# Octet scores of a fused attention and FFN layer: K interleaved by 4 octets instead of 8, Q in natural token order read in runs of 4 bytes

## Chip, core and metric

The kernel runs on one core of one Trainium2 chip. The metric is device time in microseconds (us) from one launch to its end. Engines are named as the profile names them: PE (matmul; PEld is its weight load), DVE, ACT, POOL, and SP, which issues the DMAs.

## What is computed

The input x has 8 x 1024 tokens of 512 numbers in float32. Attention here is within one token, between its 16 heads of 32 numbers; tokens do not see each other.

```
xn  = layernorm(x)
q, k, v = split(xn @ W_qkv + b_qkv)            # each (tokens, 16 heads, 32)
q = q / sqrt(32);  k = softmax(k, over the 32)
attn = einsum("thd,tgd->thg", q, k)            # 16 x 16 for each token
out  = einsum("thg,tgd->thd", attn, v)
h = gelu(rmsnorm(xn) @ ternary(w_up).T)        # 2048 wide
y = rmsnorm(h) @ ternary(w_down).T
result = x + out + y
```

## The kernel before

**Groups and tiles.** The 8192 tokens go in 16 groups of 512; a group is 4 tiles of 128 tokens. The first and the last group are written out, the 14 between are a hardware loop. After a launch part that prepares the weights (some 65 us), each group runs the same order of work, written out by hand for each engine; semaphores join the engines, and each engine executes its own list strictly in order.

**PE's order in a group.** Stages n = 0 to 3: K projection of tile n (L328), up-projection piece 4n (L345), Q projection, up piece 4n+1, V projection, up pieces 4n+2 and 4n+3. Between them `attend` slips in attention work of earlier tiles: transposes of K and Q of tile n-1 (`turn_qk`, L357), score quarters of tile n-2 (`scores`, L370) and weighted sums of tile n-3 (`weigh`, L381). After stage 3 comes the down-projection (`down`, L398: 4 tiles of 8 pieces), and a table `fill` slips the remaining attention work between its pieces: the score quarters of tiles 2 and 3, their weighted sums, and the turning of the next group's x (`turn_x`, L315). This second part is called the down part below. A score quarter is written (tile, quarter), so that (2,1) is the second quarter of tile 2.

**Octets.** A tile has 16 octets of 8 tokens. For an octet n, 16 heads x 8 tokens of K make 128 columns, and so do those of Q; one matmul of 128 x 128 gives all their products, of which only those within a token are kept. The contraction has 128 rows: high and low halves of K against high and low halves of Q. A quarter is 4 octets: four matmuls into one PSUM bank `sc`. There is one such bank, so each quarter waits (`af_ready`) until DVE's `mask` (L660) has multiplied the quarter before it by the constant `blocks` out of PSUM. Then ACT (`att_hi`, L916) and POOL (`att_lo`, L1089) split the masked scores into high and low halves, and `weigh` multiplies them with V.

**How K and Q get into place.** `turn_qk` transposes them on PE against a permutation matrix `order` into PSUM tiles `tp[0]` (K) and `tp[1]` (Q), ACT copies each into `rows` (`qk_out`, L872) while it regroups heads and tokens, and SP sends `rows` by DMA to `KT` and `QT` (`spread_k` at L251, 4 DMAs; `spread_q` at L260 to L262, 6 DMAs), since heads must change partitions. In `KT` and `QT` the 8 octets of a half tile are interleaved: consecutive columns of one octet lie 8 elements of 2 bytes apart, that is 16 bytes, both for the stationary operand (K) and for the moving operand (Q).

```
k_oct, q_oct = (t[:, i % 2].rearrange("p (i c l) -> p i l c", i=2, l=8)[:, j // 2] for t in (KT, QT))
for m in range(4):
    last = pe.matmul(sc[:, m], k_oct[:, 4 * (j % 2) + m], q_oct[:, 4 * (j % 2) + m], start=True, stop=True)
```

**DVE's order in a group.** In stage n: `k_first` (evict K at L618, its maximum and difference), mask quarter 0 of tile n-2, `k_sum` (L635 to L639), mask quarter 1, `q_first`, `h_parts` (L671, L673), mask quarter 2, `h_squares` (L680), `v_first` with two transposes (L650, L652), mask quarter 3, `h_parts`, `h_squares`. In the down part it masks tiles 2 and 3, adds residuals (L693), does the next group's layernorm and the final sums (L714). ACT's list in a stage alternates with DVE's: the exponential of K (L894), the gelus (L879), the casts of K, Q, V and of the masked scores.

Of the kernel before, what the change touches and what calls it, by code (L numbers as in the profile page):

```python
# [23 lines left out]
ALU = mybir.AluOpType  # L24
# [3 lines left out]
F16 = mybir.dt.float16  # L28
U32 = mybir.dt.uint32

P = 128
HEADS = 16
# [27 lines left out]
def layer_kernel(nc, x, w_qkv, b_qkv, w_up, w_down, out):  # L60
# [10 lines left out]
    PAIRS = FC // 2  # L71
    PAIRED = HEADS // 2
    OCT = P // 8
    assert C == 512 and D == 32 and FC == 16 and CC == 4

    x_groups = x.rearrange("a b c -> (a b) c").rearrange("(s i p) c -> s p i c", i=TILES, p=P)
# [2 lines left out]
    with ExitStack() as ctx:  # L79
        def sb(name, shape, dt):  # L80
            return ctx.enter_context(nc.sbuf_tensor(name, shape, dt))
# [4 lines left out]
        def sem(name):  # L86
# [6 lines left out]
        bias = sb("bias", [P, 3, C], F32)  # L93
        ident = sb("ident", [P, P], F16)
        minus_ident = sb("minus_ident", [P, P], F16)
        order = sb("order", [P, P], F16)
        ident32 = sb("ident32", [P, P], F32)
        blocks = sb("blocks", [P, P], F32)
        parity = sb("parity", [P, 2], F32)
# [40 lines left out]
        KT, QT, V16, af, a_hi, a_lo = (work[n] for n in ("KT", "QT", "V16", "af", "a_hi", "a_lo"))  # L140
        kr, qr, vr, v1, o0, o1, o2, K16, Q16, rows = (
            work[n] for n in ("kr", "qr", "vr", "v1", "o0", "o1", "o2", "K16", "Q16", "rows"))
# [5 lines left out]
        def part16(t, part):  # L148
# [6 lines left out]
        tp = [psum(f"tp{n}", [P, 2 * GT], F16) for n in range(2)]  # L155
        sc = psum("sc", [P, 4, P], F32)
# [24 lines left out]
        consts_made = sem("consts_made")  # L181
        max_done = sem("max_done")
        up_sum_done, dn_sum_done = sem("up_sum_done"), sem("dn_sum_done")
        consts_step, pre_thr = sem("consts_step"), sem("pre_thr")
# [21 lines left out]
        qk_turned, rows_out = sem("qk_turned"), sem("rows_out")  # L206

        kT_in, qT_in = [sem(f"kT_in{r}") for r in range(2)], [sem(f"qT_in{r}") for r in range(2)]
        sc_done, af_ready, ahi_ready, alo_ready, av_done = (
            sem("sc_done"), sem("af_ready"), sem("ahi_ready"), sem("alo_ready"), sem("av_done"))  # L210
# [11 lines left out]
        def wait_if_any(engine, semaphore, value):  # L222

            if not isinstance(value, int) or value > 0:
                engine.wait_ge(semaphore, value)
# [4 lines left out]
        @block.sync  # L230
        def _(sp):
            sp.dma_start(x_next[:], x_groups[0]).then_inc(x_loaded, 16)
            sp.dma_start(bias_rows[:], b_qkv.rearrange("(p n) -> p n", p=P)).then_inc(bias_rows_in, 16)
            for c in range(CC):
                sp.dma_start(pre["wqkv"][:, c], w_qkv[c * P:(c + 1) * P, :]).then_inc(wqkv_in[c], 16)
            sp.dma_start(bias[:].rearrange("p a b -> p (a b)"),
                         b_qkv.rearrange("(a n) -> a n", a=1).partition_broadcast(P)).then_inc(bias_in, 16)
            for c in range(4):
                sp.dma_start(pre["wup"][:, 4 * c:4 * c + 4],
                             w_up.rearrange("(f p) c -> p f c", p=P)[:, 4 * c:4 * c + 4]).then_inc(wup_in[c], 16)  # L240
            for c in range(CC):
                sp.dma_start(pre["wdn"][:, c], w_down[c * P:(c + 1) * P, :]).then_inc(wdn_in[c], 16)

            def spread_k(s, i):

                sp.wait_ge(rows_out, 8 * s + 2 * i + 1)
                src = rows[:, 0].rearrange("p (x n) -> p x n", x=8)
                dst = KT[:, i % 2].rearrange("p (x a n) -> p a x n", x=8, a=2)
                for a in range(2):
                    for row in (0, 2 * D):  # L250
                        sp.dma_start(dst[row:row + 2 * D, a], src[2 * D * a:2 * D * (a + 1)]).then_inc(kT_in[i % 2], 16)  # L251

            def spread_q(s, i):

                sp.wait_ge(rows_out, 8 * s + 2 * i + 2)
                src = rows[:, 1].rearrange("p (x n) -> p x n", x=8)
                dst = QT[:, i % 2].rearrange("p (x a n) -> p a x n", x=8, a=2)
                for a in range(2):
                    at = 2 * D * a
                    sp.dma_start(dst[0:2 * D, a], src[at:at + 2 * D]).then_inc(qT_in[i % 2], 16)  # L260
                    sp.dma_start(dst[2 * D:3 * D, a], src[at + D:at + 2 * D]).then_inc(qT_in[i % 2], 16)
                    sp.dma_start(dst[3 * D:4 * D, a], src[at:at + D]).then_inc(qT_in[i % 2], 16)  # L262

            def group(s, more):
                spread_k(s, 0)
                spread_q(s, 0)
                if more:
                    sp.wait_ge(res_ready, 4 * s + 4)
                    sp.wait_ge(xf_ready, 4 * s + 4)
                    sp.dma_start(x_next[:], x_groups[s + 1]).then_inc(x_loaded, 16)  # L270
                for i in range(1, TILES):
                    spread_k(s, i)
                    spread_q(s, i)
                for i in range(TILES):
                    sp.wait_ge(final_ready, 4 * s + i + 1)
                    sp.dma_start(out_tiles[s, i], xres[:, i]).then_inc(stored, 16)

            group(0, True)
            with sp.Fori(1, GROUPS - 1) as s:
                group(s, True)  # L280
            group(GROUPS - 1, False)
            sp.wait_ge(stored, 64 * GROUPS)
# [3 lines left out]
        def _(pe):  # L286
# [62 lines left out]
            def turn_qk(s, i, j):  # L349

                n = 2 * i + j
                pe.wait_ge((klo_ready, qlo_ready)[j], 4 * s + i + 1)
                if n >= 2:
                    pe.wait_ge(rows_out, 8 * s + n - 1)
                for m in range(PAIRED):
                    src = (K16, Q16)[j][:, m].rearrange("p a n -> p (a n)")
                    last = pe.transpose(tp[j][:, m * P:(m + 1) * P], src, order[:])  # L357
                last.then_inc(qk_turned, 1)

            def scores(s, i, j):  # L360

                n = 4 * i + j
                if j == 0:
                    pe.wait_ge(kT_in[i % 2], 128 * s + 64 * (i // 2) + 64)
                    pe.wait_ge(qT_in[i % 2], 192 * s + 96 * (i // 2) + 96)
                wait_if_any(pe, af_ready, 16 * s + n)

                k_oct, q_oct = (t[:, i % 2].rearrange("p (i c l) -> p i l c", i=2, l=8)[:, j // 2] for t in (KT, QT))
                for m in range(4):
                    last = pe.matmul(sc[:, m], k_oct[:, 4 * (j % 2) + m], q_oct[:, 4 * (j % 2) + m], start=True, stop=True)  # L370
                last.then_inc(sc_done, 1)

            def weigh(s, i, j):
# [85 lines left out]
                        if more and (i, g) in turned:  # L459
                            turn_x(s + 1, turned[i, g])  # L460

            pe.wait_ge(consts_made, 7)
            for i in range(TILES):
                turn_x(0, i, first=True)
            pe.wait_ge(xT_ready, TILES)
# [16 lines left out]
        def _(dve):  # L482
            def own_token():

                dve.wait_ge(consts_made, 7)
                dve.tensor_reduce(parity[:], ident32[:].rearrange("p (a u) -> p u a", u=2), AX.X,
                                  ALU.add).then_inc(blocks_ready, 1)
                dve.wait_ge(blocks_ready, 1)
                b3 = blocks[:].rearrange("p (a u) -> p a u", u=2)
                dve.tensor_tensor(b3, b3, parity[:].unsqueeze(1).broadcast_to([P, P // 2, 2]),  # L490
                                  ALU.mult).then_inc(blocks_ready, 1)
                dve.wait_ge(blocks_ready, 2)
# [322 lines left out]
        def _(act):  # L815
# [49 lines left out]
            def qk_out(s, i, j):  # L865
                if j == 0:
                    wait_if_any(act, sc_done, 16 * s + 4 * max(i - 1, 0))
                act.wait_ge(qk_turned, 8 * s + 2 * i + j + 1)

                tiles = 2 * s + (i - 1) // 2 + 1  # L870
                wait_if_any(act, (kT_in, qT_in)[j][(i - 1) % 2], (64, 96)[j] * tiles)
                act.copy(rows[:, j].rearrange("p (x m t) -> p x m t", x=8, m=PAIRED),  # L872
                         tp[j][:].rearrange("p (m x t) -> p x m t", x=8, m=PAIRED)).then_inc(rows_out, 1)

            def gelu(s, f):
                p = f // 2
# [138 lines left out]
        def _(pool):  # L1015
            def prepare():
                pool.memset(ident32[:], 1.0).then_inc(consts_step, 1)
                pool.memset(ident[:], 1.0).then_inc(consts_step, 1)
                pool.memset(order[:], 1.0).then_inc(consts_step, 1)
                pool.memset(minus_ident[:], -1.0).then_inc(consts_step, 1)  # L1020
                pool.memset(blocks[:], 1.0 / K_SCALE).then_inc(consts_step, 1)
                pool.memset(half[:], 0.5).then_inc(consts_made, 1)
# [4 lines left out]
                                   pattern=[[-1, P]], channel_multiplier=1).then_inc(consts_made, 1)  # L1027
                pool.affine_select(out=minus_ident[:], in_=minus_ident[:], compare_op=ALU.is_equal, fill=0.0, base=0,
                                   pattern=[[-1, P]], channel_multiplier=1).then_inc(consts_made, 1)
                for i in range(2):  # L1030
                    o3 = order[:, 64 * i:64 * i + 64].rearrange("p (q u l) -> p q u l", q=4, u=2)
                    pool.affine_select(out=o3, in_=o3, compare_op=ALU.is_equal, fill=0.0, base=-16 * i,
                                       pattern=[[-32, 4], [-1, 2], [-2, 8]],
                                       channel_multiplier=1).then_inc(consts_made, 1)
                b3 = blocks[:].rearrange("p (a b) -> p a b", b=32)

# [4 lines left out]
                                   pattern=[[32, 4], [0, 32]],  # L1041
# [149 lines left out]
```

## Time and profile before

| | |
|---|---|
| three timed runs | 1847.12, 1847.9, 1848.06 us (median 1847.9) |
| profiled execution, span from first to last instruction | 1846.1 us, that is 1.8 us under the median of the timed runs |
| busy share of the span | PE 98%, DVE 77%, ACT 59%, POOL 54% |
| granted PE clock, mean over the span | 1.000 (the 2.4 GHz level) |
| one group in the steady state | 111.25 us |

The span is that of one profiled execution. A busy PE is not PE at its peak: a matmul's duration in the rows includes its way through the array, and several overlap, so what a matmul costs the order of work is read from the distance between starts.

### The profile page before, as it was taken

Reading aid. Unit: us, or ns where it says so; the run is one execution under the profiler, and the core shown is the slowest. Engines: PE = TensorE matmul, PEld = TensorE weight load, DVE = VectorE, ACT = ScalarE, POOL = GpSimd, SP = SyncE. Lnnn points to the kernel's source line nnn. Section 1 sums busy time; section 2 is a strip of 40 time slices with the busy share of each in tenths; the row PEclk is TensorE's granted clock in tenths of the full one; section 3 lists DMA queues with packets and bytes.
Section 4 is the critical chain, followed back from the end, with each engine's and each line's share of the span. In section 5 each row is a group of like instructions: output and inputs, shape, how many; then the busy total and the mean of one; then the engine's idle time right before and its main releaser. Section 6 shows DMA issues by size and latency. Waiting matters only on the chain.

```text
span 1846.1 us, 32768 instructions
## 1 busy us (share of the span) xinstructions
PE 1800.1 (98%) x11328; PEld 947.7 (51%) x11328; DVE 1413.6 (77%) x2018; ACT 1088.4 (59%) x1520; POOL 997.5 (54%) x868
## 2 busy tenths in 40 slices
PE   1999999999999999999999999999999999999999
PEld 0555454555545555454555545555454554545554
DVE  7787786868868687786868878687786868868675
ACT  4774656647465574755647465574655746566573
POOL 2165573745737365573645737456473654737455
PEclk9999999999999999999999999999999999999999
DMA  7021221303122131222203122131221313122021
GB/s 290 17 76 47 69 58 57 68 23 80 50 66 57 30 80 45 68 51 58 68 27 80 51 63 57 33 81 45 68 51 41 77 35 79 46 68 57 24 67 47
DMA packets 293630, 113.43 MB, mean 61 GB/s; under 512 B 274016, under 2 KB 274016, under 8 KB 293088
## 3 DMA queue, kind: packets, MB, share of 16 engines
q1 hardware_dynamic: 293600, 113.04, 22.9%
q8 instruction: 18, 0.29, 0.1%
q14 instruction: 12, 0.10, 0.0%
HBM read 29.10 MB, written 16.78 MB: 25 GB/s over the span
## 4 chain that ended last, share of the span: by engine, by line
PE 94%; DVE 3%; issue 2%; ACT 1%; DMA 0%; POOL 0%; DVEq 0%; ACTq 0%; POOLq 0%
PE proj L328 26%; PE ud L398 24%; PE ud L345 23%; PE sc L370 13%; PE ov L381 3%; PE tp L357 3%; PE tp L315 2%; DVE region L671 0%; PE ud L408 0%; DVE region L680 0%; PE tp L302 0%; DVE region L618 0%; DMA x_next<-in_L_attn_x_dram 0%; ACT region L879 0%; ACT wdT L843 0%
## 5 line engine op out<-in xcount | busy, mean ns | idle before, releaser
L328 PE MATMUL proj<-wq,xT 128*128 128x512 f16 x2304 | 531.7, 380 | 20.5 <-issue 20.5
L398 PE MATMUL ud<-wdT,region 128*128 128x512 f16 x2048 | 501.1, 380 | 0.0
L345 PE MATMUL ud<-xT,wuT 128*128 128x512 f16 x2048 | 480.0, 379 | 2.0 <-ACT region L879 2.0
L1089 POOL TENSOR_TENSOR region<-region 128x512 f16<-128x512 f32 x256 | 325.6, 1277 | 122.7 <-ACT region L916 122.1
L328 PEld LDWEIGHTS proj<-wq,xT 128*128 128x128 f16 x2304 | 225.8, 99 | 288.6 <-issue 23.5
L345 PEld LDWEIGHTS ud<-xT,wuT 128*128 128x128 f16 x2048 | 198.1, 99 | 219.2 <-ACT region L879 3.8
L916 ACT CAST region<-region 128x512 f16<-128x512 f32 x256 | 159.2, 622 | 248.2 <-DVE region L660 248.2
L398 PEld LDWEIGHTS ud<-wdT,region 128*128 128x128 f16 x2048 | 192.0, 100 | 186.0
L370 PE MATMUL sc<-region 128*128 128x128 f16 x1024 | 281.6, 410 | 2.3 <-DVE region L660 2.1
L1100 POOL TENSOR_TENSOR region<-region 128x512 f32<-128x512 f32 x112 | 143.0, 1276 | 234.5 <-DVE region L680 234.5
L671 DVE TENSOR_SCALAR region<-region 128x1024 f16<-128x1024 f32 x128 | 134.8, 1053 | 167.7 <-ACT region L879 167.7
L660 DVE TENSOR_TENSOR region<-sc,blocks 128x512 f32<-128x512 f32 x256 | 172.7, 674 | 62.7 <-PE sc L370 60.3
L673 DVE SCALAR_TENSOR_TENSOR region<-region 128x1024 f16<-128x1024 f32 x128 | 210.6, 1646 | 4.4
L1069 POOL TENSOR_TENSOR region<-region,kinv 128x512 f32<-128x512 f32 x64 | 67.1, 1049 | 257.4 <-DVE kinv L639 257.4
L370 PEld LDWEIGHTS sc<-region 128*128 128x128 f16 x1024 | 139.7, 148 | 88.8 <-DVE region L660 23.3
L879 ACT ACTIVATE region<-ud 128x512 f32<-128x512 f32 x256 | 153.0, 598 | 21.9 <-PE ud L345 19.1
L618 DVE SCALAR_TENSOR_TENSOR region<-proj,ln,bias 128x512 f32<-128x512 f32 x192 | 141.5, 737 | 31.3 <-PE proj L328 31.3
L872 ACT COPY region<-tp 128x1024 f16<-128x1024 f16 x128 | 128.7, 1005 | 36.3 <-PE tp L357 36.3
L885 ACT ACTIVATE region<-region 128x1024 f32<-128x1024 f32 x128 | 136.1, 1064 | 7.9
L381 PEld LDWEIGHTS ov<-region 128*128 128x128 f16 x2048 | 94.0, 98 | 56.7
L680 DVE TENSOR_TENSOR region<-region 128x512 f32<-128x512 f32 x128 | 118.0, 922 | 0.0
L894 ACT ACTIVATE region<-region 128x512 f32<-128x512 f32 x64 | 40.5, 633 | 129.4 <-DVE region L629 129.4
(127 smaller groups left out, 2114.1 us busy)
## 6 DMA issues: line engine op xcount, KB each, us to landing
region<-region SPq DMA_DIRECT2D x384, 128.0 KB, 2.9
x_next<-in_L_attn_x_dram SPq DMA_DIRECT2D x16, 1024.0 KB, 5.3
region<-region SPq DMA_DIRECT2D x256, 64.0 KB, 2.3
out_dram<-region SPq DMA_DIRECT2D x64, 256.0 KB, 2.0
region<-in_L_ffn_w_up_dram SPq DMA_DIRECT2D x4, 1024.0 KB, 15.4
region<-in_L_ffn_w_down_dram SPq DMA_DIRECT2D x4, 1024.0 KB, 15.0
region<-in_L_attn_W_qkv_dram SPq DMA_DIRECT2D x4, 768.0 KB, 8.4
bias<-in_L_attn_b_qkv_dram SPq DMA_DIRECT2D x1, 768.0 KB, 11.7
```

The source lines that it names most:

```text
L328: last = pe.matmul(proj[n % 2][:], xT[:, part, c, i * P:(i + 1) * P], wq16[:, wpart, c, col * C:(col + 1) * C], start=(k == 0), stop=(k == ...
L345: last = pe.matmul(ud[f % 2][:], wuT[:, c, f * P:(f + 1) * P], xT[:, part, c, :], start=(c == 0 and part == 0), stop=(c == CC - 1 and part ...
L370: last = pe.matmul(sc[:, m], k_oct[:, 4 * (j % 2) + m], q_oct[:, 4 * (j % 2) + m], start=True, stop=True)
L381: last = pe.matmul(ov[:, n % 8], a[:, n], V16[:, i, :, n * D:(n + 1) * D], start=(k == 0), stop=(k == 1))
L398: last = pe.matmul(ud[i % 2][:], hT[:, part, f, i * P:(i + 1) * P], wdT[:, f, :], start=(f == 0 and part == 0), stop=(f == FC - 1 and part ...
L618: dve.scalar_tensor_tensor(out=dst, in0=proj[n % 2][:], scalar=gain[:, i:i + 1], in1=bias[:, col], op0=ALU.mult, op1=ALU.add).then_inc(pro ...
L660: dve.tensor_tensor(af[:, j % 2].rearrange("p (m n) -> p m n", m=4), sc[:], blocks[:].unsqueeze(1).broadcast_to([P, 4, P]), ALU.mult).then ...
L673: dve.scalar_tensor_tensor(out=dst[1], in0=hp, scalar=H_SCALE, in1=dst[0], op0=ALU.mult, op1=ALU.subtract).then_inc(hlo_ready, 1)
L879: act.activation(hf[:, p % 2, (f % 2) * GT:(f % 2 + 1) * GT], ud[f % 2][:], ACT.Gelu, scale=1.0 / X_SCALE).then_inc(gelu_done, 1)
L916: act.copy(a_hi[:, 4 * j:4 * j + 4].rearrange("p a b -> p (a b)"), af[:, j % 2]).then_inc(ahi_ready, 1)
L1089: pool.tensor_tensor(a_lo[:, 4 * j:4 * j + 4].rearrange("p a b -> p (a b)"), af[:, j % 2], a_hi[:, 4 * j:4 * j + 4].rearrange("p a b -> p ...
L1100: pool.tensor_tensor(hacc, hpart[:, 0] if p == 1 else hacc, hpart[:, p % 2], ALU.add).then_inc(hacc_ready, 1)
```

## The change

K's octets are interleaved by 4 instead of 8, so that consecutive columns of an octet lie 8 bytes apart. Q is not permuted at all: its transpose uses the identity, its copy into `rows` is a plain one, its DMAs move whole runs of 2,048 bytes (1,024 tokens-by-heads) instead of runs of 256, and the moving operand reads an octet as 64 runs of two elements (4 bytes), each run 256 bytes after the last within a quarter of the tokens. K's DMA runs become 128 bytes instead of 256. An octet now holds tokens 32q + 2n + u. Two more calls that build the permutation run on POOL at launch, and the waits on them count to 9 instead of 7. The diff, cut to its core:

```
+    K_LANES = 4
+    K_SETS = OCT // K_LANES
...
-        order = sb("order", [P, P], F16)
+        k_order = sb("k_order", [P, P], F16)
...
             def spread_k(s, i):
-                src = rows[:, 0].rearrange("p (x n) -> p x n", x=8)
-                dst = KT[:, i % 2].rearrange("p (x a n) -> p a x n", x=8, a=2)
+                src = rows[:, 0].rearrange("p (x n) -> p x n", x=4 * K_SETS)
+                dst = KT[:, i % 2].rearrange("p (x a n) -> p a x n", x=4 * K_SETS, a=2)
...
             def spread_q(s, i):
-                src = rows[:, 1].rearrange("p (x n) -> p x n", x=8)
-                dst = QT[:, i % 2].rearrange("p (x a n) -> p a x n", x=8, a=2)
+                src = rows[:, 1]
+                dst = QT[:, i % 2].rearrange("p (a n) -> p a n", a=2)
...
             def turn_qk(s, i, j):
-                    last = pe.transpose(tp[j][:, m * P:(m + 1) * P], src, order[:])
+                    last = pe.transpose(tp[j][:, m * P:(m + 1) * P], src, (k_order, ident)[j][:])
...
             def scores(s, i, j):
-                k_oct, q_oct = (t[:, i % 2].rearrange("p (i c l) -> p i l c", i=2, l=8)[:, j // 2] for t in (KT, QT))
+                k_oct = KT[:, i % 2].rearrange("p (i c l) -> p i l c", i=K_SETS, l=K_LANES)
+                q_oct = QT[:, i % 2].rearrange("p (g q n u) -> p n q g u", g=HEADS, q=4, n=OCT)
                 for m in range(4):
-                    last = pe.matmul(sc[:, m], k_oct[:, 4 * (j % 2) + m], q_oct[:, 4 * (j % 2) + m], start=True, stop=True)
+                    n = 4 * j + m
+                    last = pe.matmul(sc[:, m], k_oct[:, n // K_LANES, n % K_LANES], q_oct[:, n], start=True, stop=True)
...
-            pe.wait_ge(consts_made, 7)
+            pe.wait_ge(consts_made, 9)
...
             def qk_out(s, i, j):
-                act.copy(rows[:, j].rearrange("p (x m t) -> p x m t", x=8, m=PAIRED),
-                         tp[j][:].rearrange("p (m x t) -> p x m t", x=8, m=PAIRED)).then_inc(rows_out, 1)
+                if j == 0:
+                    act.copy(rows[:, 0].rearrange("p (x m t) -> p x m t", x=4 * K_SETS, m=PAIRED),
+                             tp[0][:].rearrange("p (m x t) -> p x m t", x=4 * K_SETS, m=PAIRED)).then_inc(rows_out, 1)
+                else:
+                    act.copy(rows[:, 1], tp[1][:]).then_inc(rows_out, 1)
...
-                for i in range(2):
-                    o3 = order[:, 64 * i:64 * i + 64].rearrange("p (q u l) -> p q u l", q=4, u=2)
-                    pool.affine_select(out=o3, in_=o3, compare_op=ALU.is_equal, fill=0.0, base=-16 * i,
-                                       pattern=[[-32, 4], [-1, 2], [-2, 8]],
+                o3 = k_order[:].rearrange("p (i q u l) -> p i q u l", i=K_SETS, q=4, u=2)
+                for i in range(K_SETS):
+                    pool.affine_select(out=o3[:, i], in_=o3[:, i], compare_op=ALU.is_equal, fill=0.0,
+                                       base=-2 * K_LANES * i, pattern=[[-32, 4], [-1, 2], [-2, K_LANES]],
                                        channel_multiplier=1).then_inc(consts_made, 1)
```

## Rows read from the trace of the kernel before

**Rows 1.** Page: busy time by engine; the chain that ended last, by line.
```profile
PE 1800.1 (98%) x11328; PEld 947.7 (51%) x11328; DVE 1413.6 (77%) x2018; ACT 1088.4 (59%) x1520; POOL 997.5 (54%) x868
...
PE proj L328 26%; PE ud L398 24%; PE ud L345 23%; PE sc L370 13%; PE ov L381 3%; PE tp L357 3%; PE tp L315 2%; DVE region L671 0%; PE ud L408 0%; DVE region L680 0%; PE tp L302 0%; DVE region L618 0%; DMA x_next<-in_L_attn_x_dram 0%; ACT region L879 0%; ACT wdT L843 0%
```

**Rows 2.** Busy time of one whole group, the sum over its stretches.
```profile
sum 111.25, PE 111.25 PEld 58.23 DVE 85.76 ACT 65.94 POOL 61.97; mean PE 15.89 PEld 8.32 DVE 12.25 ACT 9.42 POOL 8.85
```

**Rows 3.** Groups by form: busy us, mean ns of one; idle time before.
```profile
L370 PE MATMUL sc<-region 128*128 128x128 f16 x1024 | 281.6, 410 | 2.3 <-DVE region L660 2.1
...
L357 PE MATMUL tp<-order,region 128*128 128x128 f16 x1024 | 79.0, 220 | 0.0
```

**Rows 4.** PE's timeline around (1,1): start, us, instruction.
```profile
902.02 1.10 PE L370 MATMUL sc<-region 128*128 128x128 f16 x4
902.95 0.63 PE L357 MATMUL tp<-order,region 128*128 128x128 f16 x8
903.41 1.89 PE L345 MATMUL ud<-xT,wuT 128*128 128x512 f16 x8
```

**Rows 5.** Waits of DVE from 862.8 to 919.7: us in total, times, longest.
```profile
DVE region L671 <- ACT region L879: 7.7, 5, 2.0
DVE ksum L635 <- ACT region L894: 0.7, 1, 0.7
```

**Rows 6.** Waits of ACT in the same stretch.
```profile
ACT region L894 <- DVE region L629: 4.1, 3, 1.9
...
ACT region L872 <- PE tp L357: 2.0, 2, 1.4
ACT region L910 <- PE ov L381: 0.9, 1, 0.9
```

**Rows 7.** DVE's timeline: mask of (2,0); the next group's first K eviction.
```profile
919.04 0.68 DVE L660 TENSOR_TENSOR region<-sc,blocks 128x512 f32<-128x512 f32 x1
...
957.23 0.75 DVE L618 SCALAR_TENSOR_TENSOR region<-proj,ln,bias 128x512 f32<-128x512 f32 x1 [1.84 <-PE proj L328]
```

**Rows 8.** PE's timeline: (2,1), (3,0), (3,3), the next group's first projection.
```profile
920.11 1.11 PE L370 MATMUL sc<-region 128*128 128x128 f16 x4
...
929.15 1.08 PE L370 MATMUL sc<-region 128*128 128x128 f16 x4
...
937.84 1.09 PE L370 MATMUL sc<-region 128*128 128x128 f16 x4
...
954.43 2.75 PE L328 MATMUL proj<-wq,xT 128*128 128x512 f16 x12
```

**Rows 9.** Waits of DVE from 919.7 to 939.7.
```profile
DVE region L660 <- PE sc L370: 3.4, 4, 1.4
```

**Rows 10.** DVE's timeline: the masks of (3,2) and (3,3).
```profile
936.89 0.68 DVE L660 TENSOR_TENSOR region<-sc,blocks 128x512 f32<-128x512 f32 x1
938.96 0.69 DVE L660 TENSOR_TENSOR region<-sc,blocks 128x512 f32<-128x512 f32 x1 [1.39 <-PE sc L370]
```

**Rows 11.** Groups by form: ACT's copies out of PSUM.
```profile
L872 ACT COPY region<-tp 128x1024 f16<-128x1024 f16 x128 | 128.7, 1005 | 36.3 <-PE tp L357 36.3
...
L856 ACT COPY xT<-tp 128x1024 f16<-128x1024 f16 x64 | 64.8, 1013 | 83.5 <-PE tp L315 83.5
```

**Rows 12.** DMA queue: packets, MB, share of 16 engines.
```profile
q1 hardware_dynamic: 293600, 113.04, 22.9%
```

**Rows 13.** SP's timeline: issue of tile 3's four K DMAs.
```profile
916.60 2.71 SPq L251 DMA_DIRECT2D region<-region  x4
```

**Rows 14.** K's DMAs (L251): time from issue to landing.
```profile
DMA to landing us min/median/max: 2.6/3.0/3.8
```

**Rows 15.** POOL at launch: the wait after its constants are built.
```profile
9.76 1.67 POOL L1052 TENSOR_TENSOR root<-var,half 128x8 f32<-128x8 f32 x1 [5.88 <-DVE var L586]
```

**Rows 16.** DVE's timeline: one L673 fast, one slow.
```profile
870.82 1.23 DVE L673 SCALAR_TENSOR_TENSOR region<-region 128x1024 f16<-128x1024 f32 x1
...
896.17 2.06 DVE L673 SCALAR_TENSOR_TENSOR region<-region 128x1024 f16<-128x1024 f32 x1
```

More of the change, by code:

```diff
@@ L356, in turn_qk @@
                     src = (K16, Q16)[j][:, m].rearrange("p a n -> p (a n)")
-                    last = pe.transpose(tp[j][:, m * P:(m + 1) * P], src, order[:])
+                    last = pe.transpose(tp[j][:, m * P:(m + 1) * P], src, (k_order, ident)[j][:])
                 last.then_inc(qk_turned, 1)
             def scores(s, i, j):
-                n = 4 * i + j
                 if j == 0:
@@ L365, in scores @@
                     pe.wait_ge(qT_in[i % 2], 192 * s + 96 * (i // 2) + 96)
-                wait_if_any(pe, af_ready, 16 * s + n)
-                k_oct, q_oct = (t[:, i % 2].rearrange("p (i c l) -> p i l c", i=2, l=8)[:, j // 2] for t in (KT, QT))
+                wait_if_any(pe, af_ready, 16 * s + 4 * i + j)
+                k_oct = KT[:, i % 2].rearrange("p (i c l) -> p i l c", i=K_SETS, l=K_LANES)
+                q_oct = QT[:, i % 2].rearrange("p (g q n u) -> p n q g u", g=HEADS, q=4, n=OCT)
                 for m in range(4):
-                    last = pe.matmul(sc[:, m], k_oct[:, 4 * (j % 2) + m], q_oct[:, 4 * (j % 2) + m], start=True, stop=True)
+                    n = 4 * j + m
+                    last = pe.matmul(sc[:, m], k_oct[:, n // K_LANES, n % K_LANES], q_oct[:, n], start=True, stop=True)
                 last.then_inc(sc_done, 1)
@@ L483, in own_token @@
             def own_token():
-                dve.wait_ge(consts_made, 7)
+                dve.wait_ge(consts_made, 9)
                 dve.tensor_reduce(parity[:], ident32[:].rearrange("p (a u) -> p u a", u=2), AX.X,
@@ L1018, in prepare @@
                 pool.memset(ident[:], 1.0).then_inc(consts_step, 1)
-                pool.memset(order[:], 1.0).then_inc(consts_step, 1)
+                pool.memset(k_order[:], 1.0).then_inc(consts_step, 1)
                 pool.memset(minus_ident[:], -1.0).then_inc(consts_step, 1)
```

## Prediction

> **What bounds the kernel now.** I read the busy shares and the chain of waits first. PE is busy 98% of the span, and the chain that ended last runs almost wholly over PE's lines, 13% of it over the score matmuls that the change touches [rows 1]. By that view alone, whatever the score matmuls lose is won. So I next asked the stretch table of one steady group: PE 111.25 of 111.25 us, DVE 85.76, ACT 65.94, POOL 61.97 [rows 2]. There are 16 groups, and nothing but PE looks full. The reader should distrust this, because an engine that waits for partners in turn can be a bound at 77%. So the third view is the list of waits of DVE and ACT over the part of the group from the eviction of K in stage 1 to the first mask in the down part (862.8 to 919.7). In these 57 us DVE waits 8.4 us, always for ACT, never for PE [rows 5]. ACT waits there for DVE, and for PE only at two places: 2.0 us before the copies of turned K and Q, 0.9 us before a copy of weighted sums [rows 6]. After them ACT goes on to wait for DVE, before the exponential of K for one (4.1 us in three waits [rows 6]), so PE's lateness at these places isn't passed on. DVE and ACT hand work to each other in a ring (K evicted, exponential, gelus, squares, V turned, gelu) that PE's pace doesn't touch, and the ring is as long as PE's own list.
>
> **The price of the edit on PE.** A quarter at 902.02 is followed by the next instruction at 902.95, and by the one after at 903.41 [rows 4]. So four score matmuls hold PE 0.93 us and eight transposes 0.46 us: 230 ns against 57 ns for a matmul of the same 128 columns (mean durations 410 and 220 ns [rows 3]). The transposes read a contiguous moving operand; the scores read both operands at a step of 16 bytes. A column read by itself thus costs 230/128 = 1.8 ns against 0.45 ns.
>
> After the change Q comes in 64 pairs, and K at 8 bytes. No row shows such a read. The bounds from rows: no gain (230 ns), where a jump of 256 bytes costs per pair twice what a step of 16 costs per element; the contiguous price (57 ns); and on the dear side 410 ns, a matmul's own duration if none overlapped. 
>
> The row contradicts a rule of the Trainium skill here. "SBUF — State Buffer", section "Door 1: The DMA port swizzle", says that bf16 may stride by 8 elements (16 bytes) at full bandwidth; here that step costs 230 ns instead of 57, so the rule's view, that there is nothing to gain, is kept only as a rival. "Advanced Engine Details and Errata", section "SBUF Cachelines", asks for two hits on a 16-byte line for full speed; by it pairs would run at the contiguous price, a quarter would lose 0.70 us, and the sum below would give 1800 instead of 1804.
>
> **What PE can use of it.** Over 256 quarters 0.47 us are 120 us. But each quarter waits for the mask of the one before it.
> - The first nine quarters, (0,0) to (2,0). DVE's ring starts when PE's first K projection of the group is done (DVE waits 1.84 us for it [rows 7]): at 957.23 - 111.25 = 845.98. It reaches the mask of (2,0) at 919.04 [rows 7], 73.06 us later, without scores on its way. That mask ends at 919.72; PE starts (2,1) at 920.11 [rows 8]. So PE, however fast, comes to (2,1) only 0.39 us sooner. The rest of these nine savings, 9 x 0.47 - 0.39 = 3.8 us, becomes waiting of PE for masks.
> - The last seven quarters, (2,1) to (3,3). PE goes from 920.11 to the group's end at 954.43 [rows 8], and with 7 x 0.47 = 3.3 us less it would give 0.39 + 3.3 = 3.7 us a group. What is late next is DVE again. From 919.7 to 939.7 it waits 3.4 us for scores in all [rows 9], of which 1.4 us lie before the last mask, (3,3) [rows 10]. So the mask of (3,2), which ends at 936.89 + 0.68 = 937.57, can come at most 2.0 us sooner, and PE's (3,3), now at 937.84 [rows 8], at most 2.0 + 0.27 = 2.3 us sooner. Adding the last quarter's own 0.47 us: at most 2.75 us a group. With the contiguous price it is 2.3 + 0.70 = 3.0; with only half the saving (0.23 us a quarter) 0.39 + 7 x 0.23 = 2.0.
> - What follows (3,3) moves with it: its mask had 1.4 us of waiting, and weighted sums and the turned x depend on DVE, ACT and POOL work that shifts alike. I take 2.7 us a group for 15 groups and 3.6 us for the last, which has no next layernorm in DVE's list: 15 x 2.7 + 3.6 = 44 us.
>
> **Edits at little or no cost.** ACT's copy of K gets runs of 8 elements instead of 16, Q's gets one plain run. The copy with runs of 16 takes 1005 ns, the one of x with runs of 128 takes 1013 ns [rows 11]: run length doesn't matter, so nothing. At the far end, K's copy twice as long, 1 us a tile falls into the waits before the exponential, of 4.1 us in three tiles [rows 6]. Were that cover gone, it would cost 64 us. The transposes have contiguous permutation matrices before and after.
>
> SP's list keeps its four K and six Q DMAs, in the same order; they issue 0.68 us apart [rows 13]. K's packets double to 4 x 1024 a tile, Q's fall to an eighth. The mean packet holds an engine 0.229 x 16 x 1846.1 / 293600 = 23 ns [rows 1, 12]. K of a tile then takes 4096 / 16 x 23 ns = 5.9 us instead of 2.9; less than half of that if a packet half as long is cheaper. Tile 3 is the tight one: issue ends at 916.60 + 2.71 = 919.31 [rows 13], landing about 3.0 us later [rows 14], at 922.3, with dearer packets at 925.3. Quarter (3,0) starts at 929.15 [rows 8], or some 927 with PE ahead; Q's six DMAs follow in the queue, shorter than before. It is hidden, by 2 us. No output or x transfer is moved. Two more permutation calls on POOL come at launch, where POOL waits 5.88 us for DVE afterwards [rows 15]; two more of a fraction of a microsecond each go into that wait. Nothing.
>
> **Sum.** 1846.1 - 44 = 1802 us of span; with the 1.8 us by which the median of the timed runs exceeds that span, 1804. What the measurement can tell from no change is some 0.2%, 3.7 us.
>
> **Rivals.**
> - *The price doesn't fall.* Fetches 256 bytes apart cost twice as much each as those 16 apart, or what slows the matmul isn't the step. For it: no row shows pairs. Against: contiguous reads are four times faster on the same array. 1848 us. 7%.
> - *Pairs are dearer than single steps* (the other sign). Place: the moving read of the score matmuls, should scattered runs keep PE from overlapping them. It decides from 230 ns on, because PE is full. At 300 ns a quarter takes 0.28 us more, 256 x 0.28 = 72: 1920. At 410 ns 184 more: 2032. Against it: even at a step of 16 bytes the matmuls overlap, 230 ns from start to start at 410 ns of duration [rows 3, 4]. 7%.
> - *New collisions in the down part.* DVE's L673 takes 1.23 us or 2.06 us [rows 16], the latter where POOL works at the same time. If masks that come sooner meet POOL's subtractions two or three times a group, 0.8 us each, 2.7 us shrink to 0.5 or so: 1838. For it: DVE is the tight engine there; against: POOL's work is released by the same masks and shifts with them. 8%.
> - *PE alone bounds*, as the chain of waits says: 1846.1 - 120 + 1.8 = 1728. It needs DVE's ring to shorten by 3.8 us a group, and nothing in it waits for PE. 3%.
>
> **Chances and range.** The forecast has 75% (price anywhere from 57 to some 170 ns, since the sum hardly depends on it: 1800 to 1814). Its own range, with half a microsecond a group either way, is 1792 to 1816. The range of 8 in 10 reaches to the collisions, 1786 to 1834, and leaves out no change, slower, and PE alone. Faster by over 0.2%: 75 + 8 + 3 = 86%; within 0.2%: 7%; slower: 7%.
>
> **What would show it.** Right: distance between starts of score matmuls about 115 ns; a group of about 108.5 us; PE idle before scores, ended by DVE's mask, up from about nothing to some (120 - 44)/16 = 4.8 us a group, mostly before (0,1), (0,3), (1,1), (1,3) and (2,1); DVE 78% busy. DVE's waits for scores in the down part nearly gone up to (3,2). Wrong: the ring from first K eviction to the mask of (2,0) shorter than 73 us (something in it did wait for PE); L370 still 400 ns; waits of (3,0) for a DMA, if K's packets cost more than twice 23 ns.

## The result, and the profile after

The changed kernel takes 1808.03 us (median of 4 runs, 1807.42 to 1808.16), the kernel before 1847.98 us: a ratio of 0.9783, 95% interval 0.9769 to 0.9797. The profiled execution has a span of 1806.4 us, 39.7 less than before; a group lasts 108.85 us instead of 111.25.

The page first: busy time by engine, and the chain that ended last, by engine and by line. They answer to [rows 1].

```profile
PE 1692.5 (94%) x11328; PEld 906.2 (50%) x11328; DVE 1406.5 (78%) x2018; ACT 1084.4 (60%) x1520; POOL 995.7 (55%) x870
...
issue 27%; POOL 27%; PE 19%; DVE 19%; ACT 7%; POOLq 0%; DMA 0%; DVEq 0%; ACTq 0%
POOL region L1095 10%; PE ud L401 8%; PE proj L330 5%; DVE region L674 5%; POOL region L1106 4%; POOL region L1090 4%; DVE region L683 4%; PE ud L347 3%; ACT region L885 3%; DVE region L621 3%; POOL region L1080 2%; POOL region L1084 2%; POOL region L1071 2%; POOL xs L1066 1%; DVE region L653 1%
```

PE lost 108 us of busy time and the span only 40. The chain, which ran over PE almost alone, now wanders over all engines, 27% of it "issue", time for which the view has no cause. It suggests that PE alone no longer bounds; what does is read from the waits. Groups by form and by weight load, against [rows 3]; the idle time before a score matmul is now an item of its own:

```profile
L373 PE MATMUL sc<-region 128*128 128x128 f16 x1024 | 158.7, 289 | 64.8 <-DVE region L663 64.8
...
L373 PEld LDWEIGHTS sc<-region 128*128 128x128 f16 x1024 | 98.9, 117 | 133.0 <-DVE region L663 108.5
```

PE's timeline in one group: start, us, instruction, in brackets the idle time before and what ended it. First (0,0) and what follows it, then the quarters that waited, (3,3), the weighted sum (3,2) with the piece before it, and the next group's first projection. The row of (2,1) answers to 920.11 in [rows 8].

```profile
861.27 0.62 PE L373 MATMUL sc<-region 128*128 128x128 f16 x4
861.71 2.77 PE L330 MATMUL proj<-wq,xT 128*128 128x512 f16 x12
864.93 0.63 PE L373 MATMUL sc<-region 128*128 128x128 f16 x4 [0.45 <-DVE region L663]
...
873.40 0.62 PE L373 MATMUL sc<-region 128*128 128x128 f16 x4 [0.88 <-DVE region L663]
...
884.66 0.63 PE L373 MATMUL sc<-region 128*128 128x128 f16 x4 [0.40 <-DVE region L663]
...
893.12 0.63 PE L373 MATMUL sc<-region 128*128 128x128 f16 x4 [0.66 <-DVE region L663]
...
902.82 0.62 PE L373 MATMUL sc<-region 128*128 128x128 f16 x4 [0.98 <-DVE region L663]
...
918.51 0.63 PE L373 MATMUL sc<-region 128*128 128x128 f16 x4 [0.54 <-DVE region L663]
...
923.34 1.89 PE L401 MATMUL ud<-wdT,region 128*128 128x512 f16 x8
925.53 0.39 PE L384 MATMUL ov<-region 128*128 128x64 f16 x8 [0.29 <-ACT region L916]
...
935.11 2.75 PE L330 MATMUL proj<-wq,xT 128*128 128x512 f16 x12
```

A quarter holds PE 861.71 - 861.27 = 0.44 us, 110 ns a matmul, instead of 0.93. The time that it lost turns into waits for masks, at (0,1), (0,3), (1,1), (1,3), (2,1) and (3,3).

DVE's waits over the ring, 845.7 to 902.0, and its two ends: the mask of (2,0) and the next group's first K eviction. They answer to [rows 5] and [rows 7].

```profile
DVE region L674 <- ACT region L885: 7.7, 5, 2.0
DVE ksum L638 <- ACT region L900: 0.7, 1, 0.7
```

```profile
902.08 0.68 DVE L663 TENSOR_TENSOR region<-sc,blocks 128x512 f32<-128x512 f32 x1
...
937.90 0.75 DVE L621 SCALAR_TENSOR_TENSOR region<-proj,ln,bias 128x512 f32<-128x512 f32 x1 [1.84 <-PE proj L330]
```

The waits are the same to a tenth. From 937.90 - 108.85 = 829.05 to 902.08 the ring takes 73.03 us; before it took 73.06. DVE's waits for scores in the down part (902.6 to 922.6), against 3.4 in [rows 9], have shrunk to the one before the last mask:

```profile
DVE region L663 <- PE sc L373: 0.7, 1, 0.7
```

### The profile page after: what moved, and what is told of

Read it like the earlier page. It is cut to its first block, busy times and chain, and to the rows that moved or that the text cites. A ratio compares the mean times of both kernels' runs of the same rounds, so it can differ in the third digit from the quotient of the medians.

```text
span 1806.4 us, 32770 instructions
## 1 busy us (share of the span) xinstructions
PE 1692.5 (94%) x11328; PEld 906.2 (50%) x11328; DVE 1406.5 (78%) x2018; ACT 1084.4 (60%) x1520; POOL 995.7 (55%) x870
## 4 chain that ended last, share of the span: by engine, by line
issue 27%; POOL 27%; PE 19%; DVE 19%; ACT 7%; POOLq 0%; DMA 0%; DVEq 0%; ACTq 0%
POOL region L1095 10%; PE ud L401 8%; PE proj L330 5%; DVE region L674 5%; POOL region L1106 4%; POOL region L1090 4%; DVE region L683 4%; PE ud L347 3%; ACT region L885 3%; DVE region L621 3%; POOL region L1080 2%; POOL region L1084 2%; POOL region L1071 2%; POOL xs L1066 1%; DVE region L653 1%
## 5 line engine op out<-in xcount | busy, mean ns | idle before, releaser
L1095 POOL TENSOR_TENSOR region<-region 128x512 f16<-128x512 f32 x256 | 327.6, 1284 | 86.9 <-ACT region L922 86.0
L373 PE MATMUL sc<-region 128*128 128x128 f16 x1024 | 158.7, 289 | 64.8 <-DVE region L663 64.8
L373 PEld LDWEIGHTS sc<-region 128*128 128x128 f16 x1024 | 98.9, 117 | 133.0 <-DVE region L663 108.5
L1084 POOL TENSOR_TENSOR region<-region 128x512 f16<-128x512 f32 x64 | 81.4, 1272 | 61.5 <-ACT region L910 61.5
```

The lines of the kernel that those rows point to most:

```text
L373: last = pe.matmul(sc[:, m], k_oct[:, n // K_LANES, n % K_LANES], q_oct[:, n], start=True, stop=True)
L1095: pool.tensor_tensor(a_lo[:, 4 * j:4 * j + 4].rearrange("p a b -> p (a b)"), af[:, j % 2], a_hi[:, 4 * j:4 * j + 4].rearrange("p a b -> p ...
```

## Experiments

Eight kernels split the change, its price and its bound; four more tried what the bound suggests. The length of a group is read in each trace from the starts of PE's first projections.

**What sets the price of a score matmul.** Q alone changed (`K_LANES = 8`), K alone changed (Q permuted, copied and sent as before), both interleaved by 4, and contiguous reads (128 neighbouring columns of each, so that other tokens meet than in the reference):

```
-    K_LANES = 4                                                             # e1_q_only
+    K_LANES = 8
...
-    q_oct = QT[:, i % 2].rearrange("p (g q n u) -> p n q g u", g=HEADS, q=4, n=OCT)
+    q_oct = QT[:, i % 2].rearrange("p (i c l) -> p i l c", i=2, l=8)            # e2_k_only
+    q_oct = QT[:, i % 2].rearrange("p (i c l) -> p i l c", i=K_SETS, l=K_LANES) # e3_q_step8
...
-    pe.matmul(sc[:, m], k_oct[:, n // K_LANES, n % K_LANES], q_oct[:, n], ...)
+    pe.matmul(sc[:, m], KT[:, i % 2, n * P:(n + 1) * P], QT[:, i % 2, n * P:(n + 1) * P], ...)  # e4_contiguous
```

> Q alone is changed (natural order, runs of 4 bytes); K stays interleaved by 8, its weight load at a step of 16 bytes (148 ns before). If the moving read sets the price and the weight load lies beside it: 110 ns from start to start of score matmuls, 1808 us, as with the whole change; K's packets stay at 256 bytes. Rival, K's step sets a good part of the price: some 150 ns from start to start. Because PE waits for masks anyway, the time would even then be no more than some 1815 us, so the distance between starts decides, not the time.

> K alone is changed (interleaved by 4); Q stays interleaved by 8, read at a step of 16 bytes. If the moving read sets the price: 230 ns from start to start, 1848 us, no change against the kernel before. Rival, K's step has a part in it: starts nearer than 220 ns and a time under 1840 us.

> K and Q are both interleaved by 4: the moving operand is read at a step of 8 bytes, two elements within each 16 bytes but not adjacent. 
> The score matmuls read 128 adjacent columns of K and Q instead of those of an octet, so the scores are other numbers; everything else is as in the changed kernel. A matmul should then cost 57 ns from start to start as the transposes do, a quarter 0.23 us instead of 0.44. If DVE's ring and its down part bound: PE only waits longer for masks, 1803 to 1808 us. Rival, PE bounds: 256 x 0.21 = 54 us less, 1754 us.

PE's timelines, a quarter and the instruction after it from each, in the order e1 (two quarters), e2, e3, e4:

```profile
901.04 0.62 PE L373 MATMUL sc<-region 128*128 128x128 f16 x4
901.48 0.63 PE L359 MATMUL tp<-ident,region 128*128 128x128 f16 x8
...
905.01 0.66 PE L373 MATMUL sc<-region 128*128 128x128 f16 x4 [0.94 <-DVE region L663]
905.49 1.04 PE L401 MATMUL ud<-wdT,region 128*128 128x512 f16 x4
```

```profile
906.13 1.08 PE L374 MATMUL sc<-region 128*128 128x128 f16 x4
907.03 1.91 PE L348 MATMUL ud<-xT,wuT 128*128 128x512 f16 x8
```

```profile
906.48 0.63 PE L373 MATMUL sc<-region 128*128 128x128 f16 x4
906.93 1.04 PE L401 MATMUL ud<-wdT,region 128*128 128x512 f16 x4
```

```profile
906.10 0.39 PE L371 MATMUL sc<-region 128*128 128x128 f16 x4
906.32 1.03 PE L399 MATMUL ud<-wdT,region 128*128 128x512 f16 x4
```

Weight loads of the scores by form, in the kernel before and in e4:

```profile
L370 PEld LDWEIGHTS sc<-region 128*128 128x128 f16 x1024 | 139.7, 148 | 88.8 <-DVE region L660 23.3
```

```profile
L371 PEld LDWEIGHTS sc<-region 128*128 128x128 f16 x1024 | 66.1, 98 | 186.1 <-DVE region L661 162.9
```

| kernel | moving read (Q) | stationary step (K) | a quarter, us | mean weight load, ns | median, us (interval of the ratio to before) |
|---|---|---|---|---|---|
| before | step 16 bytes | 16 bytes | 0.93 | 148 | 1847.80 |
| e2_k_only | step 16 bytes | 8 bytes | 0.90 | 117 | 1844.11 (0.997 to 0.999) |
| e1_q_only | pairs, 4 bytes | 16 bytes | 0.43 to 0.50 | 148 | 1810.35 (0.9779 to 0.9811) |
| e3_q_step8 | step 8 bytes | 8 bytes | 0.45 | 117 | 1809.32 (0.9772 to 0.9805) |
| after | pairs, 4 bytes | 8 bytes | 0.44 | 117 | 1808.03 |
| e4_contiguous | contiguous | contiguous | 0.22 | 98 | 1806.30 (0.9757 to 0.9789) |

The moving read sets the price: with it unchanged the quarter stays at 0.90, with it alone changed it falls to 0.43 to 0.50 over the trace (median 0.47). K's step has a small part: 0.03 us of a quarter and 3.7 us of the time with Q as before, so e2 is not quite the "no change" that was expected, and its rival's marks (under 220 ns, under 1840 us) are not met either.
The last row is the one that matters for the bound. A score matmul at 56 ns instead of 110 frees another 256 x 0.22 = 56 us of PE, and the time falls by 1.7 us, where PE's own work as the bound would have given some 1808 - 56 = 1752.

**Where PE's time counts.** The same extra work, 1.76 us of score matmuls a group, at two places:

```
-    for m in range(4):
+    for m in (0, 1, 2, 3) * (2 if i == 0 else 1):      # e5_tile0_twice; i == 3 in e6_tile3_twice
```

> The changed kernel with each score matmul of tile 0 issued twice (same result): 4 x 0.44 = 1.76 us more PE work in stage 2 of each group. If DVE's ring bounds there, PE's waits of 0.45 us before (0,1) and 0.88 us before (0,3) take it up: 1808 us, at most 1810. Rival, PE bounds: 16 x 1.76 = 28 us more, 1836.

> The changed kernel with each score matmul of tile 3 issued twice (same result): the same 1.76 us a group, in the down part, where PE waits 0.54 us before (3,3) and 0.29 us later, and where nothing bounds but the chain of scores and masks. With the ring theory some 1.0 us a group come through, 16 us: about 1824. Rival, PE bounds: 1836, as for tile 0. If both this and tile 0 cost nothing, DVE bounds the down part too.

Twice tile 0: 1808.83 us (0.9773 to 0.9806 of before), a group of 108.87 us, without it 108.85: 28 us of PE work for under a microsecond. PE's waits for masks take it up, 36.9 us in all instead of 64.8. Twice tile 3: 1817.67 us (0.9822 to 0.9855), 9.6 us more where 16 were expected, 0.51 us a group instead of 1.0. The waits before (3,3) and before the weighted sum (3,2) take up the rest; both are gone in its trace.

**Shortening the ring.** The maximum of K and its subtraction are left out, in the changed kernel and in the one before. The softmax is the same but for rounding and range (the exponential of K itself must stay finite, which holds for inputs like these).

```
-    dve.tensor_reduce(kmax[:], kr, AX.X, ALU.max).then_inc(kmax_ready, 1)
-    dve.wait_ge(kmax_ready, 4 * s + i + 1)
-    dve.tensor_tensor(kr, kr, kmax[:].unsqueeze(2).broadcast_to([P, HEADS, D]), ALU.subtract).then_inc(kd_ready, 1)
...
-    act.wait_ge(kd_ready, 4 * s + i + 1)
+    act.wait_ge(proj_out, 12 * s + 3 * i + 1)
```

> The changed kernel without the maximum and its subtraction ahead of K's exponential (the softmax is the same but for rounding and range): two DVE operations of 0.69 us less in each stage, on the ring between the eviction of K and the exponential. If the ring bounds, stages 1 to 3 shorten by 1.4 us each, 4.2 us a group, up to PE's own work of 104.65 us a group and the waits left in the down part: a group of 105.3 us, 1750 us, range 1742 to 1770. Rival, PE or the down part bounds: 1803 to 1808.

> The kernel before, also without the maximum and its subtraction. There PE has no room: with the ring theory at most its waits of 0.3 us a group go, 1842 to 1848 us. Rival, DVE's ring bounded the kernel before as well: some 1780 to 1800. Against the changed kernel without the maximum this gives what the change is worth once the ring isn't in its way, some 95 us instead of 40.

With the change: 1761.11 us (0.9515 to 0.9547 of before), a group of 105.97 us. Without it: 1839.57 us (0.9940 to 0.9973), under the expected 1842 to 1848. There a group is 0.34 us shorter (110.91 us), about what was expected; the miss is the 4 us that are won before the second group starts (171.72 us into the span instead of 175.68), as they are in e7 (169.14 instead of 173.11), and no run says why. So the same two DVE operations are worth 8 us where PE is full and 47 us where DVE's ring is in the way; and the change to K and Q is worth 40 us with the ring as it was and 1839.57 - 1761.11 = 78 us with the shorter one, where some 95 were expected. PE's waits in e7, us in total, times, longest:

```profile
PE sc L373 <- DVE region L658: 26.1, 33, 1.2
```

In the changed kernel they were 64.8 us in 95 waits. The expected 1750 was missed by 11 us: the group has 105.97 us instead of 105.3, since PE still waits 0.97 us before (2,1); the ring shrank by some 2.9 us, not 4.2. In it DVE now waits for PE, before the mask of (0,0), so the shortened ring no longer runs free of PE's pace:

```profile
840.62 0.69 DVE L658 TENSOR_TENSOR region<-sc,blocks 128x512 f32<-128x512 f32 x1 [0.58 <-PE sc L373]
```

**Moving DVE work in the down part.** e9 puts the mask of (2,0) ahead of the last `h_squares`; e10 puts `add_x(s, 0)` behind the mask of (3,3), with its input kept in the idle buffer `v1` (tile 0's final sum then runs ahead of it, and the store waits for the addition); e11 does both, turns the sums of squares one piece later, and puts the mask of (2,2) ahead of DVE's `sum_squares`, which reads them; e12 is e11 without the maximum.

```
                     h_parts(s, 2 * n + 1)
+                    if n == 3:                  # e9, e11, e12
+                        mask(s, 2, 0)
                     h_squares(s, 2 * n + 1)
-                mask(s, 2, 0)
...
-                add_x(s, 0)                     # e10, e11, e12
...
+                mask(s, 2, 2)                   # e11, e12
                 sum_squares(s)
-                mask(s, 2, 2)
...
                 mask(s, 3, 3)
+                add_x(s, 0)                     # e10, e11, e12
                 add_x(s, 1)
```

> The changed kernel with one reordering on DVE: the mask of (2,0) goes ahead of the last sum of squares of stage 3, so that PE needn't wait 0.98 us before (2,1). If DVE is without a pause from there to the mask of (3,2), its work up to that mask stays the same and the gain goes: 1808 us, give or take 4. Rival, the wait before (2,1) is the loss itself: 16 x 0.98 = 16 us less, 1792 us.

> The changed kernel with another reordering on DVE: the residual addition of tile 0 (1.38 us, between the masks of (2,0) and (2,1)) goes behind the mask of (3,3), where DVE has time; its input is kept in a buffer that is free then. DVE has 1.38 us less to do before the mask of (3,2), but must then wait for the scores (2,1), which can't start before the mask of (2,0) ends: the two limits meet, 0.1 to 0.5 us a group, 1800 to 1807 us. Rival, DVE's work alone bounds the down part: 16 x 1.38 = 22 us less, 1786 us.

> Both reorderings (with the turning of the sums of squares one place later on PE, since its input now comes later). (2,1) starts 0.98 us sooner and DVE has 1.38 us less before (3,2): some 1.2 us a group come through, 1789 us, range 1784 to 1796, although neither reordering alone brings that. Rival: the sum of the two alone.

> Both reorderings and no maximum ahead of K's exponential. The ring is 2.9 us shorter and the down part's limit 1.2 us further off; PE's own work of 104.5 us a group is then almost all that is left: a group of 105.0 us, 1745 us, range 1740 to 1752. Rival: 1761, as without the maximum alone, if the down part doesn't bound there.

e9: 1804.39 us (0.9751 to 0.9783 of before), 3.6 under the changed kernel, within what was expected. PE no longer waits the 0.98 us before (2,1), but a group is only 0.22 us shorter (108.63 us). Most of it goes into a new wait for POOL before the turned sums:

```profile
901.56 0.66 PE L411 MATMUL ud<-ident,region 128*128 128x128 f32 x4 [0.62 <-POOL region L1107]
```

The waits of 0.55 us before (3,3) and 0.31 us before the weighted sum (3,2) stay what they were (0.54 and 0.29). e10: 1814.92 us (0.9807 to 0.9839), 7 us slower instead of 1 to 8 faster. DVE's timeline in it, and then POOL's:

```profile
906.52 0.69 DVE L665 TENSOR_TENSOR region<-sc,blocks 128x512 f32<-128x512 f32 x1 [0.72 <-PE sc L375]
...
909.40 0.69 DVE L665 TENSOR_TENSOR region<-sc,blocks 128x512 f32<-128x512 f32 x1 [0.41 <-PE sc L375]
...
922.83 2.73 DVE L700 SCALAR_TENSOR_TENSOR region<-region,cst 128x512 f32<-128x512 f32 x2
...
927.48 0.71 DVE L690 STREAM_TRANSPOSE region<-region 128x512 f32<-128x512 f32 x1 [0.62 <-POOL region L1094]
```

```profile
923.40 3.17 POOL L1099 TENSOR_TENSOR region<-region 128x512 f16<-128x512 f32 x2
926.53 0.91 POOL L1094 TENSOR_TENSOR region<-region 128x256 f32<-128x256 f32 x1
```

DVE waits 0.72 + 0.41 us for scores, nearly all that the addition had left free, as expected. Behind (3,3) DVE did have time: after its two additions, 2.73 us, and two more steps it still waits 0.62 us for POOL before its transpose. POOL is what is late. Its two subtractions, with DVE's additions beside them, take 3.17 us where the changed kernel has 2.92, and its next step 0.91 us instead of 0.72; together 0.44 us, and by as much PE's wait before the weighted sum (3,2) grows, from 0.29 to 0.73 us. That the additions slow POOL is read from this overlap; no run tests it alone. e11: 1805.41 us (0.9751 to 0.9784) instead of 1789. Its DVE shows one reason:

```profile
904.62 0.69 DVE L665 TENSOR_TENSOR region<-sc,blocks 128x512 f32<-128x512 f32 x1 [1.22 <-POOL region L1100]
```

The mask of (2,2) now waits 1.22 us for POOL, which must first have read the buffer that the mask of (2,0) filled; and PE waits 0.74 us before the weighted sum (3,2), as in e10. e12: 1756.75 us (0.9493 to 0.9524), the fastest kernel here, 4 us under e7, but outside its expected 1740 to 1752: a group of 105.74 us instead of 105.0. The down part has no slack engine: both reorderings uncover POOL, one ahead of the turned sums, the other behind (3,3).

## Why the prediction held

Forecast 1804, range 1786 to 1834; measured 1808.

- **K's step costs nothing beside it.** Nearly: 0.03 us of a quarter (e2). e1 lies 2.3 us above the changed kernel, in another set of runs; in the traces its group is 0.11 us longer (108.96 us), which is most of it.
- **The first nine quarters.** 0.39 us to be had. (2,1) started 954.43 - 920.11 = 34.32 us before the end of the group, of 111.25 [rows 8], and now 935.11 - 902.82 = 32.29 of 108.85: 76.93 and 76.56 us after its beginning, 0.37 sooner. The ring's length is the same to 0.03 us. That its waits don't hang on PE is shown by e5, where 28 us more PE work cost 0.8 us, and that it bounds, by e7. PE's waits for masks came to 64.8 us, 4.1 us a group, where 4.8 were forecast.
- **The last seven.** (3,3) at most 2.3 us sooner: it was 16.59 us before the end [rows 8] and is 16.60 now, so 2.41 sooner after the group's beginning, a tenth more than the "at most". The limit, DVE without a pause up to the mask of (3,2), is what the view of waits shows. e4 bears it out from PE's side, e9 from DVE's.
- **What follows (3,3) moves with it** is the term that was mis-sized. The quarter's own saving, 0.47 us in the forecast and 0.46 us measured, was to come on top; it came to nothing. The timeline has it between 923.34 and 925.53: a piece that takes 1.73 us, then 0.46 us until the weighted sum (3,2), of which the view books 0.29 to ACT. Before, the weighted sum followed the piece without a pause. Behind ACT stands DVE's transpose, and behind it POOL. The rows before, PE, ACT and POOL, and then the rows now, POOL, DVE and ACT:

```profile
943.13 1.89 PE L398 MATMUL ud<-wdT,region 128*128 128x512 f16 x8
944.86 0.40 PE L381 MATMUL ov<-region 128*128 128x64 f16 x8
```

```profile
943.93 0.59 ACT L910 COPY region<-ov 128x512 f32<-128x512 f32 x1 [0.76 <-DVE region L685]
```

```profile
939.49 2.73 POOL L1089 TENSOR_TENSOR region<-region 128x512 f16<-128x512 f32 x2
```

```profile
920.37 2.92 POOL L1095 TENSOR_TENSOR region<-region 128x512 f16<-128x512 f32 x2
923.25 0.72 POOL L1090 TENSOR_TENSOR region<-region 128x256 f32<-128x256 f32 x1
```

```profile
924.00 0.71 DVE L688 STREAM_TRANSPOSE region<-region 128x512 f32<-128x512 f32 x1 [1.73 <-POOL region L1090]
```

```profile
924.80 0.58 ACT L916 COPY region<-ov 128x512 f32<-128x512 f32 x1 [1.88 <-DVE region L688]
```

  Counted from the start of (3,3), PE came to the weighted sum 0.46 us sooner, but ACT's copy came 0.20 us later than before (924.80 - 918.51 = 6.29 us, before 943.93 - 937.84 = 6.09); POOL's two subtractions ahead of it took 2.92 us instead of 2.73. The copy had ended 0.34 us before PE came; that cover was too thin. So a group gains 0.37 + 2.03 = 2.40 us where 2.7 was forecast. In 15 groups the difference is 4.5 us, about what the sum was out: 39.7 us were won of 44. The last group, which has no next layernorm, gained 3.6 us as forecast (109.29 us from its first projection to the end, before 112.89).
- **Edits at no cost.** ACT's copies take 1.0 us as before. K's DMAs issue over 3.09 us instead of 2.71 and land after 3.8 us instead of 3.0 (median): tile 3's at 899.64 + 3.09 + 3.8 = 906.5, before (3,0) at 910.39, which starts without a wait. Hidden, as said. SP's timeline, and the landing line of the view of that DMA line over the whole span:

```profile
899.64 3.09 SPq L253 DMA_DIRECT2D region<-region  x4
```

```profile
DMA to landing us min/median/max: 2.7/3.8/5.2
```

- **The rivals.** "The price doesn't fall" and "pairs are dearer" fell with the 0.44 us; "PE alone bounds" with e4 and e5; new collisions in the down part, the longer pair of POOL subtractions among them, cost at most the 0.3 us a group above.

What stays open: which of POOL's and DVE's steps in the down part is best moved to let the whole 0.46 us reach the end. e9 to e12 show that the two that were tried aren't enough.

## What to carry to other kernels

An engine that is busy 98% of the span and carries the whole chain of waits can still have a ring of two other engines, 77% and 59% busy, running in step with it: look for stretches in which they wait only for each other, and measure their length from the point where they last waited for the busy engine. What is taken from the busy engine inside such a stretch is worth next to nothing (0.8 us for 28 us of work in e5); behind its end it counts until the next engine runs without pause. And when an edit moves the bound, an older candidate (here the two DVE operations, 8 us before, 47 us after) has to be priced again.

## What the runs showed of the hardware

A moving read of 128 two-byte columns takes PE 230 ns at a step of 16 bytes, 112 at 8 bytes, 110 in pairs 256 bytes apart (the changed kernel), and 56 contiguous (e4), all at the granted clock of 2.4 GHz. K's step beside them was 16, 8, 8 and 2 bytes. The weight load of 128 columns takes 148, 117 and 98 ns at steps of 16, 8 and 2 bytes. PE's waits of up to 1 us for masks, some 4 us in each group, left the granted clock where it was: 1.0 in the profiled run of the changed kernel. Where POOL and DVE work side by side, the one that started later took longer in two places that can be compared: POOL's subtraction at 920.37 takes 1.60 us, with DVE's addition, 1.17 us long, running since 919.78; in the kernel before, POOL started first (939.49, DVE 939.57), and its subtraction took 1.16 us and DVE's addition 1.63. No run tests this by itself.
